# Gate offsets on 128 rows, constants in two loads, swaps on ScalarE, and another order of the steps

## The edit

The tile of the gate's offsets and its ones get 128 rows; the rows from 64 on are set to zero by VectorE, and the low part is made by GpSimd. The four constant matrices of one load come in two: identity and swap as 192 columns, the two maps later in a load of their own. The three swaps scaled for the turns by chunk are made by ScalarE, with the sign taken into the sine factor. The addition of EPS for the inner factor goes from VectorE to GpSimd. Low parts of the weights, the mlp offset, the halved offset and the last additions can be made on VectorE or GpSimd, and each has a semaphore of its own so that the order is free. All five lists of steps are new.

```diff
-        const = sb("const_sb", [P, 4, P])
-        ident, to_real, to_imag, swap = (const[:, k, :] for k in range(4))
+        ident_sb, maps_sb = sb("ident_sb", [P, P + K]), sb("maps_sb", [P, 2, P])
+        ident, swap = ident_sb[:, 0:P], ident_sb[:, K:K + P]
+        to_real, to_imag = (maps_sb[:, k, :] for k in range(2))
...
-        gate_pair, ones_pair = sb("gate_pair", [GATE_ROWS, D], F32R), sb("ones_pair", [GATE_ROWS, P], F32R)
+        gate_pair, ones_pair = sb("gate_pair", [P, D], F32R), sb("ones_pair", [P, P], F32R)
...
         LOADS = in_order("""
-            cols:0 x:0 x:1 past:0 gate_rows:0 win:0 const:0 later_rows:0 past:1 coup:0 x:2 wout:0 x:3
-            win_rows:0 gain_rows:0 w1:0 wgate:0 w2:0""")
+            cols:0 x:0 past:0 coup:0 win:0 x:1 ident:0 past:1 wgate:0 gate_rows:0 win_rows:0 maps:0
+            gain_rows:0 x:2 x:3 wout:0 w1:0 w2:0 later_rows:0""")
         TENSOR = in_order("""
-            beta_bias:0 turn_x:0 turn_spiral:0 turn_spiral:1 turn_spiral:2 beta:0 turn_x:1 past_sum:0
-            spiral_total:0 past_sum:1 turn_spiral:3 beta:1 past_sum:2 past_sum:3 state_of_offset:0 couple:0
-            state:0 gate_product:0 turn_x:2 out:0 beta:2 gate_product:1 turn_x:3 out:1 gate_product:2
-            turn_x1:0 beta:3 gate_product:3 up:0 up:1 up:2 turn_x1:1 out:2 down:0 down:1 up:3 up:4 down:2
-            up:5 down:3 turn_x1:2 up:6 out:3 up:7 down:4 down:5 up:8 up:9 down:6 down:7 up:10 up:11
-            turn_x1:3 down:8 down:9 up:12 up:13 turn_y:0 down:10 down:11 up:14 down:12 up:15 up:16 turn_y:1
-            down:13 down:14 down:15 up:17 up:18 down:16 up:19 down:17 up:20 down:18 turn_y:2 down:19 up:21
-            up:22 down:20 up:23 down:21 turn_y:3 up:24 down:22 up:25 up:26 down:23 down:24 up:27 up:28 up:29
-            down:25 down:26 down:27 up:30 up:31 down:28""")
+            beta_bias:0 turn_x:0 turn_spiral:0 beta:0 turn_spiral:1 turn_spiral:2 turn_x:1 turn_spiral:3
+            past_sum:0 past_sum:1 spiral_total:0 past_sum:2 past_sum:3 beta:1 couple:0 state_of_offset:0
+            state:0 gate_product:0 turn_x:2 out:0 gate_product:1 beta:2 turn_x:3 out:1 gate_product:2
+            turn_x1:0 beta:3 gate_product:3 up:0 up:1 up:2 turn_x1:1 out:2 up:3 down:0 down:1 up:4 up:5
+            down:2 down:3 out:3 up:6 turn_x1:2 up:7 down:4 down:5 up:8 down:6 up:9 down:7 down:8 turn_x1:3
+            up:10 up:11 down:9 up:12 turn_y:0 down:10 up:13 down:11 down:12 up:14 up:15 down:13 down:14
+            up:16 up:17 turn_y:1 down:15 up:18 down:16 down:17 up:19 up:20 turn_y:2 down:18 up:21 up:22
+            down:19 down:20 up:23 up:24 down:21 down:22 turn_y:3 up:25 down:23 down:24 up:26 up:27 down:25
+            up:28 down:26 up:29 down:27 up:30 up:31 down:28""")
         SCALAR = in_order("""
-            decay_tanh:0 half_angle_sine:0 square_sine:0 sine:0 past_sums:0 past_squares:0 move_x:0 norm_x:1
-            scale_spiral:0 scale_spiral:1 move_x:1 scale_spiral:2 scale_spiral:3 high_gate_rows:0
-            centre_rows:0 high_wup:0 copy_wout:0 norm_x:2 gate_tanh:0 move_x:2 high_wdown:0 norm_x:3
-            high_wdown:1 gate_tanh:1 move_x:3 high_wup:1 first_norm:0 first_norm:1 gate_tanh:2 plain_x1:0
-            high_x1:0 norm_x1:1 activate:0 activate:1 activate:2 gate_tanh:3 plain_x1:1 high_x1:1 activate:3
-            activate:4 norm_x1:2 high_ffn:0 activate:5 plain_x1:2 activate:6 high_x1:2 activate:7 activate:8
-            activate:9 high_ffn:1 norm_x1:3 norm_y:0 plain_x1:3 high_x1:3 activate:10 activate:11
-            activate:12 plain_y:0 high_y:0 activate:13 high_ffn:2 activate:14 norm_y:1 activate:15
-            high_ffn:3 plain_y:1 high_y:1 activate:16 activate:17 activate:18 activate:19 norm_y:2
-            activate:20 activate:21 plain_y:2 norm_y:3 high_y:2 activate:22 activate:23 activate:24
-            plain_y:3 high_y:3 activate:25 activate:26 activate:27 activate:28 scale_z:0 activate:29
-            activate:30 activate:31 scale_z:1 scale_z:2 move_last:0""")
+            sine:0 half_angle_sine:0 decay_tanh:0 square_sine:0 past_sums:0 swap_parts:0 move_x:0
+            past_squares:0 norm_x:1 high_gate_rows:0 scale_spiral:0 scale_spiral:1 scale_spiral:2
+            scale_spiral:3 move_x:1 centre_rows:0 norm_x:2 copy_wout:0 gate_tanh:0 move_x:2 norm_x:3
+            high_wup:0 high_wdown:0 high_wup:1 gate_tanh:1 first_norm:0 move_x:3 first_norm:1 gate_tanh:2
+            plain_x1:0 high_x1:0 high_wdown:1 norm_x1:1 activate:0 activate:1 activate:2 plain_x1:1
+            high_x1:1 activate:3 activate:4 activate:5 gate_tanh:3 norm_x1:2 plain_x1:2 high_x1:2 activate:6
+            activate:7 high_ffn:0 activate:8 high_ffn:1 norm_x1:3 activate:9 plain_x1:3 high_x1:3
+            activate:10 norm_y:0 activate:11 activate:12 plain_y:0 high_y:0 activate:13 high_ffn:2
+            high_ffn:3 activate:14 norm_y:1 activate:15 activate:16 activate:17 activate:18 plain_y:1
+            high_y:1 norm_y:2 activate:19 activate:20 plain_y:2 high_y:2 activate:21 activate:22 activate:23
+            norm_y:3 activate:24 activate:25 plain_y:3 high_y:3 activate:26 activate:27 scale_z:0 scale_z:1
+            activate:28 move_last:0 activate:29 activate:30 activate:31 scale_z:2""")
         VECTOR = in_order("""
-            split_frequency:0 angles:0 angles:1 powers:0 x_variance:0 cosine:0 x_variance:1 norm_first:0
-            spiral:0 x_mean:1 turn_by_chunk:0 turn_by_chunk:1 past_variance:0 offsets:0 past_stats:0
-            past_stats:1 past_variance:1 rotate_in:0 x_variance:2 x_variance:3 offset_share:0 rotate_in:1
-            past_dots:0 x_mean:2 x_mean:3 x_ratio:0 low_gate_rows:0 scan:0 turn_back:0 add_swing:1 scan:1
-            turn_back:1 first_tile:0 first_tile:1 x_ratio:1 rotate_in:2 first_shift:0 first_shift:1
-            first_residual:1 x1_variance:1 low_x1:0 x1_mean:1 add_swing:2 scan:2 turn_back:2 rotate_in:3
-            x_ratio:2 x_ratio:3 low_hidden:1 low_hidden:2 first_residual:2 low_x1:1 x1_variance:2
-            dequantise:0 x1_mean:2 low_hidden:4 scan:3 turn_back:3 second_residual:0 dequantise:1
-            first_residual:3 low_x1:2 x1_variance:3 half_result:0 low_hidden:8 y_mean:0 x1_mean:3
-            dequantise:2 low_hidden:9 low_x1:3 dequantise:3 second_residual:1 low_hidden:12 half_result:1
-            second_residual:2 low_y:0 y_mean:1 low_hidden:14 half_result:2 low_y:1 second_residual:3
-            low_hidden:17 half_result:3 low_hidden:19 y_mean:2 y_mean:3 rest_of_z:0 rest_of_z:1 rest_of_z:2
-            result:0 low_y:2 low_hidden:24 low_hidden:25 low_y:3 z_mean:0 result:1 rest_of_z:3 low_hidden:28
-            z_mean:1 result:2 low_hidden:30 z_mean:2 low_last:0 last_result:0 last_result:1 last_centre:0
-            last_centre:1 last_finish:0 last_finish:1""")
+            split_frequency:0 angles:0 angles:1 x_variance:0 powers:0 cosine:0 norm_first:0 spiral:0
+            chunk_turns:0 x_variance:1 x_ratio:0 turn_by_chunk:0 turn_by_chunk:1 offsets:0 x_mean:1
+            past_stats:0 past_variance:0 past_stats:1 past_variance:1 rotate_in:0 x_variance:2 x_variance:3
+            offset_share:0 x_mean:2 low_gate_rows:0 past_dots:0 rotate_in:1 scan:0 turn_back:0 add_swing:1
+            scan:1 x_mean:3 turn_back:1 first_tile:0 first_tile:1 x_ratio:1 first_shift:0 rotate_in:2
+            first_shift:1 first_residual:1 x1_variance:1 low_x1:0 x_ratio:2 x1_mean:1 scan:2 low_wup:2
+            turn_back:2 rotate_in:3 low_hidden:1 halve_offset:0 low_wdown:0 first_residual:2 low_wdown:2
+            low_x1:1 scan:3 x1_variance:2 turn_back:3 low_hidden:4 dequantise:0 x1_mean:2 x_ratio:3
+            first_residual:3 x1_variance:3 dequantise:1 low_x1:2 x1_mean:3 second_residual:0 mlp_offset:1
+            half_result:0 second_residual:1 low_hidden:9 low_ffn:0 low_x1:3 y_mean:0 low_hidden:10
+            dequantise:2 dequantise:3 half_result:1 low_y:0 y_mean:1 low_hidden:13 low_hidden:14
+            second_residual:2 half_result:2 low_hidden:16 low_ffn:2 low_hidden:17 second_residual:3 y_mean:2
+            rest_of_z:0 low_y:1 half_result:3 low_hidden:19 y_mean:3 low_y:2 low_hidden:21 low_hidden:22
+            rest_of_z:1 rest_of_z:2 result:0 low_y:3 result:1 z_mean:0 z_mean:1 low_hidden:28 rest_of_z:3
+            result:2 low_hidden:30 finish:0 finish:1 low_last:0 z_mean:2 last_result:0 last_result:1
+            last_centre:0 last_centre:1 last_finish:0 last_finish:1""")
         POOL = in_order("""
-            x_factor:0 x_factor:1 past_factor:0 past_factor:1 add_swing:0 x_inner:0 weight_rows:0 x_factor:2
-            x_factor:3 x_inner:1 x_inner:2 x_inner:3 low_wdown:0 first_factor:0 first_factor:1 low_wup:0
-            low_wup:1 low_wup:2 low_wup:3 x1_factor:1 join_turned:2 low_hidden:0 low_wdown:1 low_wdown:2
-            low_wdown:3 mlp_offset:0 add_swing:3 x1_factor:2 low_hidden:3 join_turned:3 low_hidden:5
-            x2_factor:0 mlp_offset:1 mlp_offset:2 low_hidden:6 low_hidden:7 x1_factor:3 y_factor:0 y_inner:0
```

(140 more changed lines are left out.)

29 lines of the change are left out of this document (18 added, 11 removed).

## What the kernel has to compute

```python
def attn(x):                                  # x is already normalized
    xn = layernorm(x) * n1_g + n1_b
    beta = xn @ in_proj_w.T                   # 128 columns: 64 complex values
    c = scan(beta, sigmoid(log_decay) * exp(1j * frequency))   # decaying rotation over time
    eig = couple_heads(c)
    x = x + sigmoid(xn @ gate_w.T + gate_b) * (eig @ out_proj_w.T)
    hid = silu(layernorm(x) * n2_g + n2_b, mlp_w1, mlp_b1)     # 256 -> 1024
    return x + hid @ mlp_w2.T + mlp_b2        # 1024 -> 256
def ffn(x):                                   # weights dequantized: (q - 128) * scale
    return x + 0.5 * (silu(layernorm(x) * gamma + beta @ w1 + fc1_b) @ w2 + fc2_b)
x = x + layernorm(attn(layernorm(x)))
x = x + layernorm(ffn(layernorm(x)))
```

## The kernel as it stood

| what | before |
|---|---|
| time, median of 3 runs | 145.59 us |
| span of the profiled execution, slowest core (all cores) | 143.5 us (141.4 to 143.6) |
| TensorE busy | 126.5 us, 88%, 956 instructions |
| VectorE busy | 102.9 us, 72%, 356 instructions |
| ScalarE busy | 97.7 us, 68%, 210 instructions |
| GpSimd busy | 82.2 us, 57%, 89 instructions |

### Its profile

The page is one execution under the profiler, slowest core; times in us unless marked ns, Lnnn a source line. Parts: engine busy times, 40 slices in busy tenths (PEclk is TensorE's granted clock), DMA queues, the critical chain, the costliest instruction groups (busy, mean ns, idle before and its releaser), DMA issues.

```text
span 143.5 us, 2803 instructions; the slowest of 8 cores (141.4 to 143.6 us)
## 1 busy us (share of the span) xinstructions
PE 126.5 (88%) x956; PEld 121.2 (84%) x956; DVE 102.9 (72%) x356; ACT 97.7 (68%) x210; POOL 82.2 (57%) x89
## 2 busy tenths in 40 slices
PE   0029999999999999999699999999999999999940
PEld 0028997778799999999599999999999999999940
DVE  3998998999698969997809896186991029626472
ACT  4369658779679499555959889664639784468900
POOL 3031496058819982999926399978225702805750
PEclk9999999999999999999999999999999999999998
DMA  5899994000094360260000000000000000000132
GB/s 77 226 250 294 353 252 162 2 5 0 18 379 187 43 256 0 39 244 16 0 0 5 0 0 0 5 2 2 0 5 0 0 0 5 0 0 0 73 146 73
DMA packets 3837, 11.19 MB, mean 78 GB/s; under 512 B 560, under 2 KB 1392, under 8 KB 3056
## 3 DMA queue, kind: packets, MB, share of 16 engines
q1 hardware_dynamic: 3680, 10.90, 24.4%
q10 hardware_dynamic: 144, 0.13, 0.3%
HBM read 9.98 MB, written 1.05 MB: 77 GB/s over the span
## 4 chain that ended last, share of the span: by engine, by line
PE 73%; DVE 13%; DMA 7%; issue 4%; ACT 1%; DVEq 0%
PE ps_hid L576 9%; PE ps_hid L577 9%; PE ps_hid L578 9%; DMA scales<-s 5%; PE ps_gate L648 5%; PE ps_acc L576 3%; PE ps_acc L578 3%; PE ps_acc L577 3%; PE ps_out L667 3%; PE ps_T L603 3%; PE ps_beta L637 3%; PE ps_hid L705 2%; PE ps_out L578 2%; PE ps_out L576 2%; PE ps_out L577 2%
## 5 line engine op out<-in xcount | busy, mean ns | idle before, releaser
L549 POOL TENSOR_TENSOR hid_lo<-past,hid_hi 128x512 fp32r<-128x512 f32 x18 | 23.6, 1314 | 24.9 <-ACT hid_hi L833 24.8
L1022 ACT ACTIVATE past<-ps_hid,cols_sb 128x256 f32<-128x256 f32 x36 | 15.0, 468 | 10.9 <-PE ps_hid L578 7.6
L576 PE MATMUL ps_hid<-x1T_hi,wup_hi 128*128 128x256 f32 x64 | 18.6, 290 | 1.3 <-DVE hid_lo L1430 1.3
L1430 DVE TENSOR_TENSOR hid_lo<-ps_hid,hid_hi 128x512 fp32r<-128x512 f32 x13 | 9.0, 690 | 13.4 <-ACT hid_hi L833 13.4
L577 PE MATMUL ps_hid<-x1T_lo,wup_hi 128*128 128x256 f32 x64 | 18.1, 282 | 0.0
L578 PE MATMUL ps_hid<-x1T_hi,wup_lo 128*128 128x256 f32 x64 | 18.0, 282 | 0.0
L1022 ACT ACTIVATE ps_hid<-ps_hid,cols_sb 128x256 f32<-128x256 f32 x26 | 10.5, 443 | 10.9 <-PE ps_hid L578 5.1
L576 PE MATMUL ps_hid<-yT_hi,fup_hi 128*128 128x256 f32 x62 | 17.6, 283 | 0.0
L577 PE MATMUL ps_hid<-yT_lo,fup_hi 128*128 128x256 f32 x62 | 17.5, 283 | 0.0
L578 PE MATMUL ps_hid<-yT_hi,fup_lo 128*128 128x256 f32 x62 | 17.4, 281 | 0.0
L576 PEld LDWEIGHTS ps_hid<-x1T_hi,wup_hi 128*128 128x128 f32 x64 | 12.1, 189 | 1.7 <-DVE hid_lo L1430 1.5
(11 more groups left out here) (271 smaller groups left out, 454.9 us busy)
## 6 DMA issues: line engine op xcount, KB each, us to landing
scales<-s SPq DMA_DIRECT2D x2, 1024.0 KB, 7.3
x_in<-x_own SPq DMA_DIRECT2D x4, 256.0 KB, 6.8
past<-x_past SPq DMA_DIRECT2D x2, 512.0 KB, 7.8
wup_raw<-w SPq DMA_DIRECT2D x1, 1024.0 KB, 12.6
wdown_raw<-w SPq DMA_DIRECT2D x1, 1024.0 KB, 15.0
wup_raw<-q SPq DMA_DIRECT2D x1, 1024.0 KB, 4.7
wdown_raw<-q SPq DMA_DIRECT2D x1, 1024.0 KB, 4.8
out<-rows_g SPq DMA_DIRECT2D x3, 256.0 KB, 2.5
```

Of the source, the lines that this page charges most:

```text
L549: nc.gpsimd.tensor_tensor(low, plain, high.bitcast(F32), ALU.subtract).then_inc(low_done, 1)
L576: nc.tensor.matmul(dst, w_hi, a_hi, start=start, stop=False, **kw)
L1022: last = nc.scalar.activation(plain[:, h, :], hidden(q, h), ACT.Silu, bias=bias[:, m:m + 1])
L1430: nc.vector.tensor_tensor(low, plain, high.bitcast(F32), ALU.subtract).then_inc(direct_done, 1)
```

## A guess before measuring

TensorE, hardly stopping from 14.31 us to its last product, was taken as the bound. Terms 1.1 - 0.3 + 0.2 + 0.6 = 1.6 us off 145.59 gave 144.0 us, 8 times in 10 between 142.5 and 145.8.

## On the chip

Change in run time: -0.51%.

The changed kernel takes 144.96 us (median of 8 runs, 143.95 to 145.11) against 145.56 us before, timed beside it. The ratio of the two is 0.9949, with a 95% interval of 0.9924 to 0.9974, so the change saves 0.74 us (0.5% of 145.5), between 0.4 and 1.1. The forecast was 144.0.

What follows compares the result with a forecast made beforehand.

Steps and rivals of the forecast that it cites:

- The start: Start of TensorE's work: 1.1 us gained by earlier steady work, 0.3 taken back for a wait, 0.2 gained ahead of the state.
- The 1.1 us: At the start: block 1 statistics and scaled swaps leave VectorE's way, so TensorE works steadily from 13.2 instead of 14.31 us.
- The 0.3 us taken back: At the start: squares of the past come after the move of x, so TensorE waits 0.3 us for later scaled spirals.
- The wait of 0.2 us ahead of the state: TensorE's wait of 0.22 us ahead of the state goes, filled by the second projection; counted as 0.2 us saved.
- The 128-row tile: In the gate: 128 rows remove a tile-height price of 0.15 us on transposes behind each of four offset products, 0.6 us.
- The rest: Low parts and additions shared anew between VectorE and GpSimd, neither full: counted as nothing, with stalls risked from 40 to 100 us.
- the other side: Feed-forward half: late low parts or turned blocks on VectorE starve TensorE, 3 us against 1.6 saved, 147.0; slower by over 0.5%: 0.16.

## Review

### Why the prediction missed

**The main cause.** The change saves 0.74 us and not 1.6, because its new lists of steps from the first gate product on, among them the ones that put low parts and additions on VectorE, cost TensorE about 0.7 us. Shown: with the changed first part and the 128-row tile, but every list of before from the first gate product on, the kernel took 143.59 us, a ratio of 0.9899 to before against 0.9949 for the whole change, and the way from the first gate product to the last product took 111.3 to 111.4 us on every core, where the whole change takes 112.1. Nothing but the lists differs between the two kernels. Against the kernel before (112.0), the whole change is no faster at all from the first gate product on: what the tile gives there, the lists take. The intervals of the two ratios overlap a little (0.9826 to 0.9971 and 0.9924 to 0.9974), so the kernel's time alone does not prove the difference. The stretches do, with at most 0.2 us between the eight cores of an execution, and the spans agree: the mean core took 141.3 us over four executions with the lists of before and 142.15 us over eight of the whole change.

**The start, forecast 1.1 minus 0.3 plus 0.2 = 1.0 us.** The direction was right, and the sum came near by two errors against each other. The 1.1 us ran from TensorE in steady work at 14.31 us before to 13.2 us after. But 14.31 us was the start on one core, whose first load landed at 3.60 us where it landed at 2.34 to 2.60 on the other seven. In the mean core steady work began at 13.3 us with the old start (with the first turned spiral, over three profiled executions) and at 12.9 us with the new one (with the first projection, over six), about 0.5 us sooner. On the slowest core after, it was 14.14: the statistics of block 0 now stand ahead of the decay powers, its block of x landed late, and VectorE waited 0.73 us for it. The 0.3 us taken back for a wait for the scaled spirals did not come: no timeline shows that wait. The wait of 0.2 us ahead of the state is gone, as forecast. Together the first gate product starts at 24.95 us with the old start and at 24.2 with the new one, 0.75 us sooner in the mean core. The metric takes the latest core, and there it was 1.25 us (26.15 and 24.9), but from so few executions this number is chance in part.

**The 128-row tile, forecast 0.6 us.** The mechanism was right, its place and its size were not. I counted 0.15 us for the transposes behind each pair of 64-row products, from the lengths in the chain. From start to start the transposes lose only about 0.06 us (0.49 for 0.43). The larger part stands ahead of the 64-row products: their weights are not loaded while the gate's products run, which takes 0.28 us of each gate (1.82 against 1.54 us from the gate products to the offset's). With the tile alone put back on 64 rows in the changed kernel, the way from the first gate product to the first up product took 15.80 us instead of 14.43, and the kernel 146.41 us; with the tile alone widened in the kernel before, it took 14.77 instead of 15.75. So the tile is worth 1.0 to 1.4 us up to the first up product. Part of that is given back behind it: widened alone in the kernel before, it shortened the way from the first gate product to the last product by 0.7 us (112.0 to 111.3) and the kernel by 0.55 us. That this is near the 0.6 forecast is luck.

**The rest, counted as nothing, with stalls named as a risk.** This step failed. "Neither is full in any stretch, so I count nothing" took the mean share of an engine for its slack. VectorE went from 31.4 to 35.4 us busy of the 40 between 40 and 80 us, and TensorE found low parts late at several places: the distance between products was 0.30, 0.47 and 0.50 us at 63.7, 66.9 and 98.7 us, for a normal 0.12. In place of nothing, the new lists cost 0.7 us (112.1 against 111.4 us from the first gate product to the last one). That is the story that the prediction told for the other side, stalls in the feed-forward half, with a smaller size: 0.7 us and not 3.

**The sum.** From the first gate product on, 0.7 us for the tile and 0.7 lost by the lists leave nothing, and 0.75 us are left from the start, beside 0.74 measured. Without the new lists the other two terms gave 1.5 us (a ratio of 0.9899, of 145.5 us) where 1.6 was forecast. Cut at the first up product, the same change is 0.75 for the start, 1.3 up to the first up product and minus 1.4 behind it (97.7 against 96.3 us on seven of eight cores). About half of these 1.4 us belong to the lists. The other half came under the lists of before too, once the feed-forward part began earlier: it took 96.5 us behind the tile alone and 96.9 behind the tile and the new start. The closeness of 0.75 and 0.74 is not exact knowledge: over all executions with known spans the mean core gained 0.5 us (142.6 to 142.15) and the slowest 0.75 (143.55 to 142.8).

**What was not so simple.** No single step of the lists was found that costs the 0.7 us. With the second part of before put behind the changed lists up to the first up product, the kernel took 145.91 and, with one late low part and one inner factor moved, 146.11 us; with the first part of before ahead of the changed second part it took 148.61 us; with two steps moved away from two of the waits it took 145.74 us, the waits coming back larger. Which of the new placements costs most, the low parts on VectorE or the order alone, was not tried and stays open.

### What to carry to other kernels

Split a kernel whose bound engine never idles into stretches between landmarks on that engine, on every core, before and after: a change of half a per cent here was +0.75, +1.3 and -1.4 us. Compare mean core with mean core: the row at 14.31 us, from which the gain at the start was forecast, was that of the latest core. A product on 64 rows between products on 128 cost here at both its edges, so look at the weight loads ahead of it as well as at what runs behind; padding it with zeros to 128 rows took the cost away. Shares below one on VectorE and GpSimd did not make work moved between them free: an operation of VectorE with two SBUF inputs that started within one of GpSimd took 1.65 us for 0.68.

### What the runs showed of the hardware

The 64-row tile among 128-row products cost about 0.34 us each time (0.28 ahead, the rest behind), for two products of 0.22 us.

TensorE's first products took twice as long as the same products later, for several microseconds, while the granted clock in the rows was 1.00 (2.4 GHz) throughout: after the change, the projection of block 0 took 2.04 us at 14.14 us, and the same products of block 1 took 1.03 us.

```profile
14.00:16.00 2.00, 1.86 (x5) 1.53 (x6) 1.52 (x9) 2.00 (x9) 1.06 (x3) 1.00 1.13 384
22.98 1.03 PE L656 MATMUL ps_beta<-xT,win_raw 128*128 128x256 f32 x4
```

The eight cores of one execution had their first gate product up to 2.4 us apart (23.68 to 26.06 before), although from there on their ways to the end were the same within 0.2 us on seven of them. Two things differ between the cores. The first load landed from 2.3 to 3.6 us, and the slow products ended at different times, before the change at about 15 us on core 7 and 19 us on core 6:

```profile
16.29 1.03 PE L705 MATMUL ps_hid<-past,spiral_tab 128*128 128x256 f32 x4
17.65 1.91 PE L705 MATMUL ps_hid<-past,spiral_tab 128*128 128x256 f32 x4
```

The first row is core 7's, the second core 6's. Their first loads landed within 0.1 us of each other (2.46 and 2.52 us), and their first gate products started at 23.68 and 25.93 us, so most of the 2.2 us between these two cores comes from the slow products. What ended them is not shown. The metric takes the latest core, so such a spread of the start goes fully into it.
